# Cross-attention's first four steps by head group instead of by token tile, and the order of the prologue's loads and work

## The chip, the cores and the metric

The kernel runs on the 8 cores of one Trainium2 chip. Each core takes 4 of the 32 batch rows and nothing is exchanged between cores. The metric is the device time of the slowest core in microseconds (us), as a median over runs. The engines are named as in the profile: PE (TensorE), DVE (VectorE), ACT (ScalarE), POOL (GpSimd) and SP (SyncE, which here only issues DMAs).

## The reference, cut to what matters

Three blocks follow one another, each added to the residual stream: cross-attention, a selective scan, and attention with a mixture of experts. The change touches the first alone:

```python
def _L0_xattn_ref(x, h_ctx_kv, wq, wk, wv, wo, wk_ctx, wv_ctx, q_norm_w, k_norm_w):
    ...
    q = rms_norm((x @ wq).reshape(B, L, NUM_HEADS, HEAD_DIM), q_norm_w)
    k = rms_norm((x @ wk).reshape(B, L, NUM_KV_HEADS, HEAD_DIM), k_norm_w)
    v = (x @ wv).reshape(B, L, NUM_KV_HEADS, HEAD_DIM)
    k_ctx = rms_norm((h_ctx_kv @ wk_ctx).reshape(B, T, NUM_KV_HEADS, HEAD_DIM), k_norm_w)
    v_ctx = (h_ctx_kv @ wv_ctx).reshape(B, T, NUM_KV_HEADS, HEAD_DIM)
    ...
    return out @ wo

x = x + _L0_xattn_ref(_layernorm(x, axis=-1), ctx_2048, ...)
```

In the lines left out q and k are rotated (RoPE), the keys of the context and of x are joined, and a softmax with a causal mask over the x part weighs the values. Per core x is 4 x 64 tokens of 256 numbers, the context 4 x 128 tokens of 256; there are 16 query heads in 4 groups that share a key/value head of width 128.

## The kernel before

The 256 tokens of a core are two tiles of 128 partitions (`t` = 0, 1), and with each tile goes the context of its two batch rows. Cross-attention (`cross_attention`) runs in 8 steps; a step is one head group `g` with one tile `t`, in the order of the list `XA_ORDER`: (0,0), (1,0), (0,1), (1,1), (2,0), (3,0), (2,1), (3,1). All products are made of three passes over operands that are split in a rounded part and its rest ("high" and "low"): `w.round` on ACT (L110) makes the high part of a weight piece, `w.rest` on DVE or POOL (L115) the low part, and `x_split` and `context_split` do the same for the normalised, transposed tokens (ACT L394, DVE L510) and for the context (ACT L436, DVE L494). The products stand at L126 on PE.

A step has three products: `project_q` (6 matmuls of 512 columns from `XT` and piece q of the group), `project_context` (12 of 256 columns from `CT` and piece kv), and `project_kv` (6 of 256 columns). Their results go to two PSUM banks `J0` and `J1` in turn; a bank is written again when ACT and DVE have both read it (`refill`). After `project_q`, DVE makes three RoPE products (`rope`, L518 to L521) and ACT then squares four heads (L398). After the other two, ACT squares three heads and copies the context's values (`VC`, L413), and DVE makes the remaining products and copies (L533, L518 to L521, L542). POOL turns the sums of squares into inverse norms and scales q and k (`norms`: L682, L671, L673, L677, then L691 and the same three lines). PE transposes the scaled heads (`q_turn` L756, `k_turn` L763), which ACT and DVE copy out (L423, L548), and `scores` follow (L776). `run(s)` is the rest of a step (maxima L561 on DVE, exponentials L431 on ACT, division L555 on DVE, transposes L785, the copies `PT` by ACT L449 and by DVE L589, values, output product) and holds the projections of step s + 2.

Each engine works strictly in the order in which its instructions are written, and waits for semaphores there. Ahead of `run(0)` stands a prologue written out by hand for each engine, which holds all the projections of steps 0 and 1. Its token tile 0 is normalised first (`moments` DVE L498 and L501, `deviation` POOL L659 and L661, `normalise_tokens` DVE L505, `x_turn` PE L718). Before the change the prologue brings both head groups 0 and 1 with tile 0, so that weight pieces 0 to 3 are needed, and tile 1 is transposed and split last, just ahead of `run(0)`, whose `project_q(2)` is the first to use it.

SP loads on one queue, in order: tile 0 of x (128 KB), piece 0 (512 KB), context of tile 0 (256 KB), piece 1, four tables of 64 KB (RoPE and norm weights, which DVE combines at L625 ahead of its first `rope`), pieces 2 and 3, tile 1 of x, context of tile 1, then pieces 4 to 11 and small tables. A piece from 12 on goes to the slot of the piece 12 before it, and SP waits until the last step that uses that piece (`XA_LAST`) has read it.

Of the kernel before, what the change touches and what calls it, by code (L numbers as in the profile page):

```python
# [27 lines left out]
NT = TOKENS // P  # L28
# [10 lines left out]
NG, REP = 4, 4  # L39
# [19 lines left out]
SLOTS = 12  # L59
# [77 lines left out]
def ring(names, banks=2):  # L137

    return {name: (n % banks, n // banks) for n, name in enumerate(names)}
# [129 lines left out]

XA_ORDER = [(g, t) for pair in range(0, NG, 2) for t in range(NT) for g in (pair, pair + 1)]
XA_STEPS = len(XA_ORDER)
XA_LAST = {g: max(s for s, (group, _) in enumerate(XA_ORDER) if group == g) for g in range(NG)}
TILE0_LAST = max(s for s, (_, t) in enumerate(XA_ORDER) if t == 0)
# [9 lines left out]
def cross_attention(nc, X, xd, d, w, tables, first):  # L285
# [6 lines left out]
    with ExitStack() as ctx:  # L292
# [36 lines left out]
        ot_hi, ot_full, wo_done, x_full = sem("ot_hi"), sem("ot_full"), sem("wo_done"), sem("x_full")  # L329

        j_names = [(n, s) for s in range(XA_STEPS) for n in ("q", "ctx", "kv")]
        j_use = ring([("x", 0)] + j_names[:6] + [("x", 1)] + j_names[6:] + ["scan0", "scan1"])
        scan_banks = [J[j_use[n][0]] for n in ("scan0", "scan1")]
        t_names = [("q", 0), ("k", 0)]
        for s in range(XA_STEPS):
# [20 lines left out]
        def step(s):  # L356
            return XA_ORDER[s]

        block = ctx.enter_context(nc.Block())

        @block.sync
        def _(sp):
            x_src = xd.rearrange("(t p) n -> p t n", p=P)
            sp.dma_start(X[:, 0, :], x_src[:, 0, :]).then_inc(x_in[0], 16)
            w.load(sp, 0)
            sp.dma_start(ctx_raw[:, :, CT_TILE[0]], d["ctxT"][:, :, CT_TILE[0]]).then_inc(ctx_in[0], 16)
            w.load(sp, 1)
            for dst, src in ((cos, d["cos"]), (sin, d["sin"]), (normw[0], d["qnorm"].partition_broadcast(P)),
                             (normw[1], d["knorm"].partition_broadcast(P))):
                sp.dma_start(dst[:, :], src).then_inc(tab_in, 16)  # L370
            for j in range(2, 4):
                w.load(sp, j)
            sp.dma_start(X[:, 1, :], x_src[:, 1, :]).then_inc(x_in[1], 16)
            sp.dma_start(ctx_raw[:, :, CT_TILE[1]], d["ctxT"][:, :, CT_TILE[1]]).then_inc(ctx_in[1], 16)
            for j in range(4, SLOTS):
                w.load(sp, j)
            load_tables(sp, tables, d)
            for j in range(SLOTS, 2 * SLOTS - 1):
                name, g = XA_PIECES[j - SLOTS]
                if name == "o":  # L380
                    sp.wait_ge(wo_done, XA_LAST[g] + 1)
                else:
                    bank, before = j_use[name, XA_LAST[g]]
                    sp.wait_ge(J_full[bank], before + 1)
                w.load(sp, j)

        @block.scalar
        def _(act):
# [18 lines left out]
            def project_context(s):  # L407
                bank, n = j_use["ctx", s]
                act.wait_ge(J_full[bank], n + 1)
                kv = J[bank][:, :].rearrange("p (b n) -> p b n", b=2)  # L410
                for b in range(2):
                    square(s, 5 + b, kv[:, b, 0:HD])
                act.activation(VC[s % 3][:], kv[:, :, HD:], ACT.Copy).then_inc(J_act[bank], 1)  # L413

            def project_kv(s):
                bank, n = j_use["kv", s]
                act.wait_ge(J_full[bank], n + 1)
                square(s, 4, J[bank][:, 0:HD]).then_inc(J_act[bank], 1)

            def q_copy(s):  # L420
                bank, n = t_use["q", s]
                act.wait_ge(T_full[bank], n + 1)
                act.activation(QT[s % 2][:].rearrange("p b (h l) -> p h b l", h=REP),  # L423
                               T[bank][:, :].rearrange("p (h b l) -> p h b l", h=REP, b=2), ACT.Copy).then_inc(T_read[bank], 1)
# [9 lines left out]
            def context_split(t):  # L434
                act.wait_ge(ctx_in[t], 16)
                act.activation(CT[:, HI, :, CT_TILE[t]], ctx_raw[:, :, CT_TILE[t]], ACT.Copy).then_inc(ct_hi, 1)  # L436
# [34 lines left out]
            x_split(0)  # L471
            context_split(0)
            w.round(act, 1)
            w.round(act, 2)
            project_q(0)
            project_context(0)
            w.round(act, 3)
            project_kv(0)
            context_split(1)
            q_copy(0)  # L480
            project_q(1)
            project_context(1)
            project_kv(1)
            x_split(1)
            for s in range(XA_STEPS):
                run(s)
            first.logarithm(act)
# [3 lines left out]
        def _(dve):  # L491
# [135 lines left out]
                dve.scalar_tensor_tensor(sinw[j][:, half:], sin[:, half:], scale, normw[j][:, :half], ALU.mult, ALU.mult).then_inc(tabs, 1)  # L627
            dve.wait_ge(tabs, 2)
            project_q(0)
            w.rest(dve, 2)  # L630
            moments(1)
            project_context(0)
            project_kv(0)
            w.rest(dve, 3)
            project_q(1)
            context_split(1)
            normalise_tokens(1)
            k_copy(0)
            project_context(1)
            project_kv(1)  # L640
            maxima(0)
            x_split(1)
            for s in range(XA_STEPS):
                run(s)
            first.positive(dve, scan_banks[0])
# [4 lines left out]
        def _(pool):  # L650
# [44 lines left out]
                scaled(slice(4, 7)).then_inc(qn_full, 1)  # L695

            first.constants(pool)
            norms(0)
            deviation(1)
            norms(1)  # L700
            for s in range(XA_STEPS):
                if s < len(CONVERTED_TABLES):
# [10 lines left out]
        def _(pe):  # L713
# [126 lines left out]
            project_q(0)  # L840
            project_context(0)
            project_kv(0)
            project_q(1)
            q_turn(0)
            project_context(1)
            k_turn(0)
            project_kv(1)
            scores(0)
            x_turn(1)
            x_parts(1)  # L850
            for s in range(XA_STEPS):
                run(s)

# [866 lines left out]
```

## Time and profile before

| | us |
|---|---|
| Median of 3 runs (lowest, highest) | 326.55 (324.82, 326.66) |
| The profiled execution, its own time | 327.68 |
| Its span on the slowest core, core 7 (all cores: 319.9 to 325.8) | 325.8 |
| PE busy in the span | 269.2 (83%) |
| DVE, ACT, POOL busy in the span | 213.6, 171.9, 170.8 |

The span runs from a core's first to its last instruction. A row of a timeline gives the start in us from the span's start, the duration in us, the engine, the line, the operation with what it writes and reads, and in brackets the idle time of the engine just before it with what ended it. A window's row gives the length, each engine's busy time and instruction count, and under PEclk the granted TensorE clock as a share of full speed: 1.00 is the 2.4 GHz level and 0.50 the 1.2 GHz level.

### The profile page before, as it was taken

Reading aid. Unit: us, or ns where it says so; the run is one execution under the profiler, and the core shown is the slowest. Engines: PE = TensorE matmul, PEld = TensorE weight load, DVE = VectorE, ACT = ScalarE, POOL = GpSimd, SP = SyncE. Lnnn points to the kernel's source line nnn. Section 1 sums busy time; section 2 is a strip of 40 time slices with the busy share of each in tenths; the row PEclk is TensorE's granted clock in tenths of the full one; section 3 lists DMA queues with packets and bytes.
Section 4 is the critical chain, followed back from the end, with each engine's and each line's share of the span. In section 5 each row is a group of like instructions: output and inputs, shape, how many; then the busy total and the mean of one; then the engine's idle time right before and its main releaser. Section 6 shows DMA issues by size and latency. Waiting matters only on the chain. (4 is left out here: it accounts for less than half of the span.)

```text
span 325.8 us, 5578 instructions; the slowest of 8 cores (319.9 to 325.8 us)
## 1 busy us (share of the span) xinstructions
PE 269.2 (83%) x1922; PEld 247.3 (76%) x1922; DVE 213.6 (66%) x460; ACT 171.9 (53%) x514; POOL 170.8 (52%) x187
## 2 busy tenths in 40 slices
PE   5376987889879695866868599999999789999995
PEld 4365876679679484655647599989998579999994
DVE  3576698888888666997995434444443354776762
ACT  3164665656657268876504125455553246656631
POOL 3168567787777421556564646576553204434432
PEclk9977899999999799585555699999999999999999
DMA  6996740440243021000000020333221704555001
GB/s 165 254 344 202 160 138 17 140 148 7 65 144 93 24 64 61 7 2 0 0 3 1 0 66 0 106 111 106 84 93 54 223 6 128 167 183 156 2 0 35
DMA packets 11709, 28.98 MB, mean 89 GB/s; under 512 B 2368, under 2 KB 4672, under 8 KB 11456
## 3 DMA queue, kind: packets, MB, share of 16 engines
q1 hardware_dynamic: 10848, 26.16, 25.9%
q0 software_dynamic: 688, 2.39, 3.2%
q8 instruction: 16, 0.26, 0.3%
q14 instruction: 13, 0.11, 0.1%
q10 hardware_dynamic: 144, 0.07, 0.1%
HBM read 29.13 MB, written 0.26 MB: 90 GB/s over the span
## 5 line engine op out<-in xcount | busy, mean ns | idle before, releaser
L110 ACT ACTIVATE w_high<-w_raw 128x1024 fp32r<-128x1024 f32 (+1 forms) x53 | 50.1, 951 | 28.4 <-DMA w_raw<-w_attn_dram 13.9
L115 POOL TENSOR_TENSOR w_low<-w_raw,w_high 128x1024 fp32r<-128x1024 f32 (+1 forms) x23 | 51.3, 2232 | 14.0 <-ACT w_high L110 13.6
L1548 POOL TENSOR_TENSOR me_HH<-me_hw,me_HH 128x256 fp32r<-128x256 f32 x25 | 22.2, 887 | 37.8 <-ACT me_HH L1450 37.7
L115 DVE TENSOR_TENSOR w_low<-w_raw,w_high 128x768 fp32r<-128x768 f32 (+1 forms) x30 | 32.4, 1084 | 6.2 <-ACT w_high L110 6.1
L126 PE MATMUL sa_J<-sa_HT,w_high 128*128 128x256 f32 x128 | 26.0, 301 | 3.8 <-DVE sa_HT L1240 3.8
L682 POOL TENSOR_TENSOR xa_t<-xa_t 128x512 f32<-128x512 f32 x8 | 15.6, 1950 | 22.1 <-DVE xa_t L521 22.1
L126 PE MATMUL xa_J<-w_high,xa_XT 128*128 128x512 f32 (+1 forms) x64 | 21.8, 396 | 6.3 <-ACT xa_sq L398 4.6
L1065 PE MATMUL ss_Y<-ident,ss_cs 128*128 128x128 f32 x64 | 17.1, 422 | 8.0 <-POOL ss_cs L1032 8.0
L126 PEld LDWEIGHTS sa_J<-sa_HT,w_high 128*128 128x128 f32 x128 | 20.6, 199 | 4.0 <-DVE sa_HT L1240 4.0
L555 DVE TENSOR_SCALAR xa_PR<-xa_PR,xa_rinv 128x192 f32<-128x192 f32 x32 | 23.1, 764 | 0.6
L992 DVE TENSOR_TENSOR_SCAN ss_state<-ss_decay,ss_bx 128x512 f32<-128x512 f32 x16 | 21.7, 1354 | 2.1 <-POOL ss_bx L1021 2.1
L1032 POOL TENSOR_TENSOR ss_cs<-ss_cy 128x256 f32<-128x256 f32 x14 | 14.4, 1029 | 16.2 <-DVE ss_cy L979 16.2
L126 PE MATMUL me_ACC<-w_high,me_HH 128*128 128x256 f32 x100 | 22.4, 287 | 0.2
L1286 POOL TENSOR_TENSOR sa_PR<-sa_PR,sa_rinv 128x256 f32<-128x256 f32 x16 | 9.8, 614 | 23.8 <-DVE sa_rinv L1217 23.8
L1065 PEld LDWEIGHTS ss_Y<-ident,ss_cs 128*128 128x128 f32 x64 | 13.3, 295 | 10.9 <-POOL ss_cs L1032 10.7
L943 ACT ACTIVATE ss_decay<-si_dt,A 128x126 f32<-128x126 f32 x64 | 19.5, 387 | 2.7 <-POOL si_dt L263 2.0
L1450 ACT ACTIVATE me_HH<-me_hw 128x256 fp32r<-128x256 f32 x25 | 10.4, 417 | 18.8 <-DVE me_hw L1515 18.4
L785 PE MATMUL xa_T<-ident,xa_PR 128*128 128x128 f32 x64 | 10.5, 288 | 11.6 <-DVE xa_PR L555 11.6
L1212 DVE TENSOR_REDUCE sa_nmax<-sa_S 128x2 f32<-128x256 f32 x16 | 6.8, 425 | 19.7 <-PE sa_S L1320 19.7
L1171 ACT ACTIVATE sa_PR<-sa_S,sa_nmax 128x128 f32<-128x128 f32 x32 | 11.5, 363 | 15.6 <-DVE sa_nmax L1212 15.6
L126 PEld LDWEIGHTS xa_J<-w_high,xa_XT 128*128 128x128 f32 x64 | 12.9, 212 | 8.8 <-ACT xa_sq L398 5.0
L126 PE MATMUL me_G<-me_HT,w_high 128*128 128x256 f32 x100 | 19.0, 284 | 0.4 <-issue 0.4
(243 smaller groups left out, 913.0 us busy)
## 6 DMA issues: line engine op xcount, KB each, us to landing
w_raw<-w_attn_dram SPq DMA_DIRECT2D x28, 512.0 KB, 5.2
w_raw<-w_moe_dram SPq DMA_DIRECT2D x25, 384.0 KB, 3.7
sel_e<-sel_e_dram POOLq DMA_DIRECT2D x1, 1408.0 KB, 7.9
sel_bc<-sel_bc_dram POOLq DMA_DIRECT2D x1, 768.0 KB, 8.8
xa_ctx_raw<-ctxT_dram SPq DMA_DIRECT2D x2, 256.0 KB, 9.2
X<-x_dram SPq DMA_DIRECT2D x2, 128.0 KB, 7.3
out_dram<-X SPq DMA_DIRECT2D x1, 256.0 KB, 2.2
w_x<-xproj_dram SPq DMA_DIRECT2D x1, 160.0 KB, 13.9
```

The source lines that it names most:

```text
L110: act.activation(self.part(HI, j), self.raw(j), ACT.Copy).then_inc(self.rounded, 1)
L115: engine.tensor_tensor(self.part(LO, j), self.raw(j), self.part(HI, j), ALU.subtract).then_inc(self.ready(j)[0], 1)
L126: last = pe.matmul(out, lhs(a), rhs(b), start=start and (a, b) == THREE[0], stop=stop and (a, b) == THREE[-1], **kw)
L555: done = dve.tensor_scalar(PR[b][:, pair, :], PR[b][:, pair, :], rinv[b][:, pair:pair + 1], None, ALU.mult)
L682: pool.tensor_tensor(t1[s % 2][:, 0:4, :], t1[s % 2][:, 0:4, :], t2[s % 2][:, 0:4, :], ALU.add).then_inc(t_sum, 1)
L785: mm = pe.transpose(T[bank][:, part * 256 + pair * P:part * 256 + (pair + 1) * P], PR[b][:, pair, col:col + P], ident[:])
L943: last = act.activation(decay[q % DECAY_RING][:, m, :, 1:], inputs[t].dt[:, half, :].rearrange("p (b l) -> p b l", l=LEN)[:, :, 1:], ACT.E ...
L992: dve.tensor_tensor_scan(state[q % RING][:].rearrange("p m t -> p (m t)"), decay[q % DECAY_RING][:].rearrange("p m b l -> p (m b l)"), bx[ ...
L1032: pool.tensor_tensor(cs[q % RING][:], cy[q % RING][:, 0:2, :], cy[q % RING][:, 2:4, :], ALU.add).then_inc(cs_full, 1)
L1065: mm = pe.matmul(Y[:, t, half, :], cs[q % RING][:, m, :], ident[:], start=False, stop=q % PER_HALF == PER_HALF - 1 and m == 1, skip_group_ ...
L1171: last = act.activation(PR[h % 2][:, t, :], S[h % 2][:, t * P:(t + 1) * P], ACT.Exp, bias=nmax[h % 2][:, t:t + 1], accum_out=rsum[h % 2][: ...
L1548: pool.tensor_tensor(HH[i % 2][:, LO], hw[i % 2][:], HH[i % 2][:, HI], ALU.subtract).then_inc(hh_full, 1)
```

## The change

`XA_ORDER` becomes (0,0), (0,1), (1,0), (1,1), followed by the same four steps as before. Steps 0 and 1 are then head group 0 with both tiles, so the prologue needs weight pieces 0 and 1 and both tiles; pieces 2 and 3 are first used in `run(0)`. The rest follows from that. SP loads tile 1 of x and its context ahead of pieces 2 and 3. The bank ring has ("x", 1) after three projections instead of six. On ACT the rounding of piece 2 goes from a place ahead of `project_q(0)` to one behind `context_split(1)`, that of piece 3 to a place ahead of `project_kv(1)`, and `x_split(1)` comes ahead of `context_split(1)`. On DVE `normalise_tokens(1)`, `context_split(1)` and `x_split(1)` come ahead of `project_q(1)`, and the rests of pieces 2 and 3 later. On POOL `deviation(1)` comes ahead of `norms(0)`. On PE `x_turn(1)`, `q_turn(0)` and the wait for the split tile stand ahead of `project_q(1)`. The number of instructions of each engine that compute stays the same. `XA_LAST[0]` falls from 2 to 1, so that SP may load pieces 12, 13 and 16 one step earlier; the last step with tile 0 stays step 5.

```diff
--- before.py
+++ after.py
@@ -269,7 +269,7 @@
 
 
 
-XA_ORDER = [(g, t) for pair in range(0, NG, 2) for t in range(NT) for g in (pair, pair + 1)]
+XA_ORDER = [(0, 0), (0, 1), (1, 0), (1, 1), (2, 0), (3, 0), (2, 1), (3, 1)]
 XA_STEPS = len(XA_ORDER)
 XA_LAST = {g: max(s for s, (group, _) in enumerate(XA_ORDER) if group == g) for g in range(NG)}
 TILE0_LAST = max(s for s, (_, t) in enumerate(XA_ORDER) if t == 0)
@@ -329,7 +329,7 @@
         ot_hi, ot_full, wo_done, x_full = sem("ot_hi"), sem("ot_full"), sem("wo_done"), sem("x_full")
 
         j_names = [(n, s) for s in range(XA_STEPS) for n in ("q", "ctx", "kv")]
-        j_use = ring([("x", 0)] + j_names[:6] + [("x", 1)] + j_names[6:] + ["scan0", "scan1"])
+        j_use = ring([("x", 0)] + j_names[:3] + [("x", 1)] + j_names[3:] + ["scan0", "scan1"])
         scan_banks = [J[j_use[n][0]] for n in ("scan0", "scan1")]
         t_names = [("q", 0), ("k", 0)]
         for s in range(XA_STEPS):
@@ -368,11 +368,9 @@
             for dst, src in ((cos, d["cos"]), (sin, d["sin"]), (normw[0], d["qnorm"].partition_broadcast(P)),
                              (normw[1], d["knorm"].partition_broadcast(P))):
                 sp.dma_start(dst[:, :], src).then_inc(tab_in, 16)
-            for j in range(2, 4):
-                w.load(sp, j)
             sp.dma_start(X[:, 1, :], x_src[:, 1, :]).then_inc(x_in[1], 16)
             sp.dma_start(ctx_raw[:, :, CT_TILE[1]], d["ctxT"][:, :, CT_TILE[1]]).then_inc(ctx_in[1], 16)
-            for j in range(4, SLOTS):
+            for j in range(2, SLOTS):
                 w.load(sp, j)
             load_tables(sp, tables, d)
             for j in range(SLOTS, 2 * SLOTS - 1):
@@ -471,17 +469,17 @@
             x_split(0)
             context_split(0)
             w.round(act, 1)
-            w.round(act, 2)
             project_q(0)
             project_context(0)
-            w.round(act, 3)
             project_kv(0)
+            x_split(1)
             context_split(1)
+            w.round(act, 2)
             q_copy(0)
             project_q(1)
             project_context(1)
+            w.round(act, 3)
             project_kv(1)
-            x_split(1)
             for s in range(XA_STEPS):
                 run(s)
             first.logarithm(act)
@@ -627,19 +625,19 @@
                 dve.scalar_tensor_tensor(sinw[j][:, half:], sin[:, half:], scale, normw[j][:, :half], ALU.mult, ALU.mult).then_inc(tabs, 1)
             dve.wait_ge(tabs, 2)
             project_q(0)
-            w.rest(dve, 2)
             moments(1)
             project_context(0)
+            normalise_tokens(1)
             project_kv(0)
-            w.rest(dve, 3)
+            context_split(1)
+            x_split(1)
+            w.rest(dve, 2)
             project_q(1)
-            context_split(1)
-            normalise_tokens(1)
             k_copy(0)
             project_context(1)
             project_kv(1)
             maxima(0)
-            x_split(1)
+            w.rest(dve, 3)
             for s in range(XA_STEPS):
                 run(s)
             first.positive(dve, scan_banks[0])
@@ -695,8 +693,8 @@
                 scaled(slice(4, 7)).then_inc(qn_full, 1)
 
             first.constants(pool)
+            deviation(1)
             norms(0)
-            deviation(1)
             norms(1)
             for s in range(XA_STEPS):
                 if s < len(CONVERTED_TABLES):
@@ -840,14 +838,14 @@
             project_q(0)
             project_context(0)
             project_kv(0)
+            x_turn(1)
+            q_turn(0)
+            x_parts(1)
             project_q(1)
-            q_turn(0)
             project_context(1)
             k_turn(0)
             project_kv(1)
             scores(0)
-            x_turn(1)
-            x_parts(1)
             for s in range(XA_STEPS):
                 run(s)
 
```

On PE, between `project_kv(0)` and `project_context(1)`; `xa_qn0` holds the scaled heads of step 0, `xa_xn` the normalised tokens, `xa_T0` and `xa_J0`, `xa_J1` are PSUM banks. Before:

```order
L126 MATMUL xa_J1<-w_high,xa_XT 128x256
L126 MATMUL xa_J0<-w_high,xa_XT 128x512
L126 MATMUL xa_J0<-w_low,xa_XT 128x512
L126 MATMUL xa_J0<-w_high,xa_XT 128x512 x2
L126 MATMUL xa_J0<-w_low,xa_XT 128x512
L126 MATMUL xa_J0<-w_high,xa_XT 128x512
L756 MATMUL xa_T0<-ident,xa_qn0 128x128 x4
L126 MATMUL xa_J1<-w_high,xa_CT 128x256
```

After:

```order
L126 MATMUL xa_J1<-w_high,xa_XT 128x256
L716 MATMUL xa_J0<-ident,xa_xn 128x128 x2
L754 MATMUL xa_T0<-ident,xa_qn0 128x128 x4
L126 MATMUL xa_J1<-w_high,xa_XT 128x512
L126 MATMUL xa_J1<-w_low,xa_XT 128x512
L126 MATMUL xa_J1<-w_high,xa_XT 128x512 x2
L126 MATMUL xa_J1<-w_low,xa_XT 128x512
L126 MATMUL xa_J1<-w_high,xa_XT 128x512
L126 MATMUL xa_J0<-w_high,xa_CT 128x256
```

Both transposes now stand ahead of the second `project_q`, which goes to the other bank.

On DVE, from what follows the first `rope` to the first row of the second; `xa_CT` is the split context, `xa_XT` the split tile, `xa_t10` and `xa_t20` RoPE products of step 0, `xa_t11` of step 1. Before:

```order
L115 TENSOR_TENSOR w_low<-w_raw,w_high 128x1024
L498 BN_STATS xa_stats<-X 128x6
L500 MEMSET xa_scrap 128x1
L501 BN_AGGR xa_mv<-xa_stats 128x2
L533 TENSOR_TENSOR xa_t10<-xa_J0,xa_normw1 128x256
L518 TENSOR_TENSOR xa_t10<-xa_J1,xa_cosw1 128x128
L519 TENSOR_TENSOR xa_t20<-xa_J1,xa_sinw1 128x64
L521 TENSOR_TENSOR xa_t20<-xa_J1,xa_sinw1 128x64
L542 COPY xa_VS0<-xa_J1 64x128 x2
L115 TENSOR_TENSOR w_low<-w_raw,w_high 128x1024
L518 TENSOR_TENSOR xa_t11<-xa_J0,xa_cosw0 128x512
```

After:

```order
L499 BN_AGGR xa_mv<-xa_stats 128x2
L531 TENSOR_TENSOR xa_t10<-xa_J0,xa_normw1 128x256
L503 TENSOR_SCALAR xa_xn<-X,xa_mv,xa_rstd 128x256
L516 TENSOR_TENSOR xa_t10<-xa_J1,xa_cosw1 128x128
L517 TENSOR_TENSOR xa_t20<-xa_J1,xa_sinw1 128x64
L519 TENSOR_TENSOR xa_t20<-xa_J1,xa_sinw1 128x64
L540 COPY xa_VS0<-xa_J1 64x128 x2
L492 TENSOR_TENSOR xa_CT<-xa_ctx_raw,xa_CT 128x2x256
L508 TENSOR_TENSOR xa_XT<-xa_J0,xa_XT 128x2x128
L115 TENSOR_TENSOR w_low<-w_raw,w_high 128x1024
L516 TENSOR_TENSOR xa_t11<-xa_J1,xa_cosw0 128x512
```

The first rest of a weight piece here moved from the front of this stretch to its end; the normalised tile, the context's and the tile's split stand between the two `rope`s.

On ACT, from the rounding behind the first context split to step 1's values; `xa_ss0` and `xa_ss1` are the sums of squares of steps 0 and 1, `xa_VC1` step 1's context values. Before:

```order
L110 ACTIVATE w_high<-w_raw 128x1024 x2
L398 ACTIVATE xa_sq,xa_ss0<-xa_J1 128x128 x4
L398 ACTIVATE xa_sq,xa_ss0<-xa_J0 128x128 x2
L413 ACTIVATE xa_VC0<-xa_J0 128x256
L110 ACTIVATE w_high<-w_raw 128x1024
L398 ACTIVATE xa_sq,xa_ss0<-xa_J1 128x128
L436 ACTIVATE xa_CT<-xa_ctx_raw 128x2x256
L423 ACTIVATE xa_QT0<-xa_T0 128x4x2x64
L398 ACTIVATE xa_sq,xa_ss1<-xa_J0 128x128 x4
L398 ACTIVATE xa_sq,xa_ss1<-xa_J1 128x128 x2
L413 ACTIVATE xa_VC1<-xa_J1 128x256
L398 ACTIVATE xa_sq,xa_ss1<-xa_J0 128x128
```

After:

```order
L396 ACTIVATE xa_sq,xa_ss0<-xa_J1 128x128
L392 ACTIVATE xa_XT<-xa_J0 128x2x128
L434 ACTIVATE xa_CT<-xa_ctx_raw 128x2x256
L110 ACTIVATE w_high<-w_raw 128x1024
L421 ACTIVATE xa_QT0<-xa_T0 128x4x2x64
L396 ACTIVATE xa_sq,xa_ss1<-xa_J1 128x128 x4
L396 ACTIVATE xa_sq,xa_ss1<-xa_J0 128x128 x2
L411 ACTIVATE xa_VC1<-xa_J0 128x256
L110 ACTIVATE w_high<-w_raw 128x1024
L396 ACTIVATE xa_sq,xa_ss1<-xa_J1 128x128
```

The roundings of pieces 2 and 3 moved from around step 0's squares to either side of step 1's.

## Rows read from the trace of the kernel before

**Rows 1.** The cores' spans and mean granted clock.
```profile
core 1: 323.6 us, clock 0.926
...
core 5: 324.5 us, clock 0.895
...
core 7: 325.8 us, clock 0.905
```

**Rows 2.** Waits of core 7, 0 to 50 us: in total, times, longest.
```profile
PE xa_J L126 <- ACT xa_sq L398: 4.6, 2, 4.2
```

**Rows 3.** Timeline of ACT, core 7: the rounding of piece 2.
```profile
16.13 1.06 ACT L110 ACTIVATE w_high<-w_raw 128x1024 fp32r<-128x1024 f32 x1 [5.22 <-DMA w_raw<-w_attn_dram]
```

**Rows 4.** Timeline of DVE, core 7: first rope's end, a rest, step 0's copy.
```profile
14.22 0.41 DVE L521 TENSOR_TENSOR xa_t<-xa_J,xa_sinw 128x256 f32<-128x256 f32 x1
17.22 1.23 DVE L115 TENSOR_TENSOR w_low<-w_raw,w_high 128x1024 fp32r<-128x1024 f32 x1 [2.58 <-ACT w_high L110]
...
37.27 0.69 DVE L589 COPY xa_PT<-xa_T 128x512 f32<-128x512 f32 x1
```

**Rows 5.** Timeline of DVE, core 5, from the tables to step 0's copy.
```profile
14.78 0.29 DVE L625 SCALAR_TENSOR_TENSOR xa_cosw<-xa_cos,xa_normw 128x128 f32<-128x128 f32 x1 [2.21 <-DMA xa_normw<-knorm_dram]
...
16.78 0.41 DVE L521 TENSOR_TENSOR xa_t<-xa_J,xa_sinw 128x256 f32<-128x256 f32 x1
...
19.55 0.41 DVE L498 BATCH_NORM_STATS2 xa_stats<-X 128x6 f32<-128x256 f32 x1
20.00 0.18 DVE L501 BATCH_NORM_AGGREGATE xa_mv<-xa_stats 128x2 f32<-128x6 f32 x1
...
21.30 0.58 DVE L542 COPY xa_VS<-xa_J 64x128 f32<-64x128 f32 x2
...
23.52 0.69 DVE L518 TENSOR_TENSOR xa_t<-xa_J,xa_cosw 128x512 f32<-128x512 f32 x1
...
29.72 0.56 DVE L561 TENSOR_REDUCE xa_nmax<-xa_S 128x2 f32<-128x384 f32 x1
...
31.91 0.17 DVE L552 RECIPROCAL xa_rinv<-xa_rsum 128x2 f32<-128x2 f32 x1 [0.38 <-ACT xa_PR L431]
...
35.92 0.69 DVE L589 COPY xa_PT<-xa_T 128x512 f32<-128x512 f32 x1
```

**Rows 6.** Timeline of DVE, core 1: first rope's end, step 0's copy.
```profile
17.53 0.41 DVE L521 TENSOR_TENSOR xa_t<-xa_J,xa_sinw 128x256 f32<-128x256 f32 x1
...
36.66 0.69 DVE L589 COPY xa_PT<-xa_T 128x512 f32<-128x512 f32 x1
```

**Rows 7.** Timeline of POOL, core 0: `deviation(1)` and the q part of `norms(1)`.
```profile
22.01 0.18 POOL L659 TENSOR_TENSOR xa_rstd<-xa_mv,xa_lneps 128x1 f32<-128x1 f32 x1
...
25.45 1.04 POOL L677 TENSOR_TENSOR xa_qn<-xa_t,xa_rs 128x512 f32<-128x512 f32 x1
```

**Rows 8.** Timeline of PE, core 0: the second `project_q`, first scores.
```profile
16.16 0.47 PE L126 MATMUL xa_J<-w_high,xa_XT 128*128 128x512 f32 x1 [0.32 <-issue]
...
17.40 0.40 PE L126 MATMUL xa_J<-w_high,xa_XT 128*128 128x512 f32 x1
...
24.78 0.88 PE L776 MATMUL xa_S<-xa_KT,xa_QT 128*128 128x192 f32 x2 [1.42 <-issue]
```

**Rows 9.** Timeline of PE, core 5: the second `project_q`, then `q_turn(0)`.
```profile
20.59 0.77 PE L126 MATMUL xa_J<-w_high,xa_XT 128*128 128x512 f32 x1 [0.20 <-issue]
...
23.29 1.05 PE L756 MATMUL xa_T<-ident,xa_qn 128*128 128x128 f32 x4
```

**Rows 10.** Timeline of ACT, core 5: a rounding, a kv square, step 1's values.
```profile
19.33 1.10 ACT L110 ACTIVATE w_high<-w_raw 128x1024 fp32r<-128x1024 f32 x1
20.43 0.28 ACT L398 ACTIVATE xa_sq<-xa_J 128x128 f32<-128x128 f32 x1
...
26.43 0.42 ACT L413 ACTIVATE xa_VC<-xa_J 128x256 f32<-128x256 f32 x1
```

**Rows 11.** Window of core 0 that begins just after the clock fell.
```profile
25.00:28.30 3.30, 3.30 (x13) 3.30 (x13) 1.51 (x7) 0.00 (x0) 3.06 (x6) 0.50 0.94 289
```

## The prediction

> **What bounds the kernel now.** I read the cores' spans first, since the metric is the slowest core: core 7 has 325.8 us, core 5 324.5, core 1 323.6 [rows 1]. A term counts only as far as it moves the last of these. Then the waits of the first 50 us, which is where the change lies, and the timelines of the engines there. On core 7 PE waits 4.2 us at one stroke for ACT's squares [rows 2], and the reason stands in ACT's timeline: ACT sits idle for 5.22 us until piece 2 lands, and rounds it from 16.13 to 17.19 [rows 3], while the first `rope` on DVE, whose end would have let ACT square step 0's q, was over at 14.22 + 0.41 = 14.63 [rows 4]. The piece is not needed by the work that stands behind it. That is 2.56 us of step 0 on core 7.
>
> I measure the prologue between two marks that both kernels have: R, the end of the first `rope` (nothing ahead of R is changed), and P, the start of DVE's copy of step 0's second half (L589), behind which the steps run as before. Core 7: R 14.63, P 37.27, so 22.64 [rows 4]. Core 5: R 16.78 + 0.41 = 17.19, P 35.92, so 18.73 [rows 5]. Core 1: R 17.53 + 0.41 = 17.94, P 36.66, so 18.72 [rows 6]. The three are slow for different reasons: cores 5 and 1 get their tables late (DVE waits 2.21 us for them on core 5 [rows 5]) and run well from there, core 7 has its tables early and loses time behind R. The change can only alter P - R.
>
> **The change part by part.** Behind R the new order is one chain, and I add it up.
>
> R to the second `project_q`. `moments(1)` begins at R, since ahead of it the rest of piece 2 is gone: from L498 to the end of L501 is 20.00 + 0.18 - 19.55 = 0.63 [rows 5]. POOL now does `deviation(1)` ahead of `norms(0)`; the same two pieces stand one behind the other on core 0 before, from 22.01 to 25.45 + 1.04 = 26.49, so 4.48 [rows 7]. With 0.1 to pick up, the scaled heads are there at R + 5.2. `q_turn(0)` follows, 0.70 to 1.05 (the row at 23.29 lasts 1.05 [rows 9]; 0.70 is my estimate of it at full clock, by the ratio of the two `project_q` below). So the second `project_q` begins at about R + 6.2. Beside this chain DVE normalises tile 1 and splits context and tile; I estimate that it ends within 0.2 of the same time, as it waits for the same POOL instructions, and for ACT's two splits. Before, this product began on core 5 at 20.59 [rows 9], R + 3.4, since its tokens had long been split: here the change costs 2.8.
>
> The product itself: 23.29 - 20.59 = 2.70 at half clock [rows 9], 17.40 + 0.40 - 16.16 = 1.64 at full clock [rows 8]. These are the two ends for this term, 1.06 apart.
>
> Then, by core 5: from the second `rope` to the copy of step 1's values 26.43 + 0.42 - 23.52 = 3.33 [rows 5, 10]. Behind it ACT now rounds piece 3: 20.43 - 19.33 = 1.10 to the next instruction [rows 10]. From the kv square that follows to DVE's last copy 21.30 + 0.58 - 20.43 = 1.45 [rows 5, 10]. Two maxima, 2 x 0.56 = 1.12 [rows 5]. DVE's rest of piece 3, which stands there now: 1.23 [rows 4]; the exponentials run under most of it, and I count it whole because the division behind it is DVE's. From the division to the copy L589, unchanged: 35.92 - 31.91 = 4.01 [rows 5]. With 0.05 for the hand-over to DVE:
>
> 6.2 + 2.70 + 0.05 + 3.33 + 1.10 + 1.45 + 1.12 + 1.23 + 4.01 = 21.2, or 20.1 at full clock.
>
> So P - R becomes 20.1 to 21.2 on every core, whatever piece 2 does. Against that: core 5 18.73 (+1.4 to +2.5), core 1 18.72 (+1.4 to +2.5), core 7 22.64 (-2.5 to -1.4). What goes is the wait for piece 2 on ACT, and `x_turn(1)` with its split between the scores and `project_q(2)`; what comes late next is tile 1 itself, which DVE, POOL, PE and ACT hand round four times ahead of the second `project_q`.
>
> Which clock? In the stretch from `project_kv(0)` to the second `project_q`, about four us, PE would have only the two small transposes. On core 0 the clock had fallen at 25.0 (0.50 until 28.3, [rows 11]), and the gap in front of the scores that were running then was 1.42 [rows 8]: gaps of that size, with little between, were enough. I take the half clock, 21.2.
>
> The Trainium skill, "TensorE: Matmul & The Clock Gate", section "HAM oscillation — how this bites in real kernels", ties the slow clock to long gaps in which PE does nothing, and no single gap of the new order would be long. By it the sum would be 20.1 and the change worth 0.1 on the slowest core; core 0's rows speak against it.
>
> The rest costs nothing that I can find. Tile 1 and its context (384 KB) take the place of pieces 2 and 3 on SP's queue. On core 7 piece 2 (512 KB) landed by 16.13 [rows 3], so the smaller load should be there by then; that bounds the delay of `moments(1)` by 1.5 there, and core 7 has 1.4 to spare. Pieces 2 and 3 land later by that load, and are rounded later than R + 4 and R + 12. Earlier loads of pieces 12, 13 and 16 only fill time in which SP waits. The 6 steps behind keep their instructions.
>
> The spans: core 5 324.5 + 2.5 = 327.0, core 1 323.6 + 2.5 = 326.1, core 7 325.8 - 1.4 = 324.4. The slowest is now core 5, 1.2 above the old slowest. The profiled execution took 327.68 (span and 1.9 around it) and would take 328.9; it lay 1.1 over the median of the runs, so for the median I say 326.55 + 1.2 = 327.8. About 1% is what a measurement of this kernel can tell from no change, and this is 0.4%.
>
> **The rivals.**
>
> Faster: in the timed runs the tables land early everywhere, so that the slowest core is one like core 7, held by piece 2. For it: core 7 was the slowest here, by 1.3. Against it: with core 7 cured, cores 5 and 1 stand right behind, and they lose. Without such cores: 326.55 - 1.4 = 325.2, with the full clock 326.55 - 2.5 = 324.1.
>
> No change: the full clock lasts through the second `project_q`. Core 5 then gets 324.5 + 1.4 = 325.9, the time 326.7. For it speaks that the second `project_q` on core 0 ran at full speed [rows 8]; against it that PE had been busier ahead of that one.
>
> Slower: the half clock lasts, through step 1's context product and step 0's. Each has 12 matmuls of 256 columns, as many columns as the 6 of 512 in `project_q`, so 1.06 each: 327.8 + 2.1 = 329.9. It decides if PE waits long enough between the scores and the first transposes of step 0, which now stand behind the rest of piece 3. For it: PE has nothing to do while maxima, exponentials and division run, once `project_q(2)` is done. Against it: `project_q(2)`, 1.64 to 2.70 long, fills the front of that gap.
>
> **How the numbers follow.** Forecast 0.5, no change by full clock 0.2, faster 0.15, slower 0.15. The range 324.4 to 330.2 leaves out the far ends of the faster case and some of the slower one; the forecast's own is 326.7 to 328.9. Faster by over 1% (below 323.3) needs the faster case and luck with the clock: 0.07. Slower by over 1% (above 329.8) is the slower case: 0.15. Within 1%: 0.78.
>
> **What would show it.** In the changed kernel: ACT squares step 0's q right behind R; the second `project_q` begins 5.9 to 6.4 behind R, with the window's granted clock at 0.50; P - R is 20 to 21.5 on every core, and its spread, 3.9 us before between cores 5 and 7, is under 1.5; the slowest core is one with late tables. Wrong if the second `project_q` starts at R + 5 or earlier, if tile 1 lands behind R on a core that was slow, or if P - R falls under 18.7 on cores like 5: then the gain is real.

## The result, and the profile after

The changed kernel took 328.46 us (median of 4 runs, 328.11 to 332.61) beside 325.69 us of the kernel before (4 runs): ratio 1.0106, 95% interval 1.0064 to 1.0148. Run again later beside 23 runs of before, it took 327.44 us (12 runs) against 326.58: ratio 1.0032, interval 1.0000 to 1.0063. So it is slower, by 0.3 to 1.1%; the two intervals just miss each other, the second rests on more runs and just reaches no change, while the mean span of the cores, below, is clear of it. The ratios compare fast runs alone and are not the quotients of the medians beside them. The forecast was 327.8, that is + 0.4%.

First the cores of the changed kernel in its profiled run (328.42 us):

```profile
core 0: 326.5 us, clock 0.900
core 1: 324.0 us, clock 0.910
...
core 6: 324.7 us, clock 0.921
```

The timeline of ACT on core 0, the slowest, answers to [rows 3, 10]:

```profile
14.49 0.28 ACT L396 ACTIVATE xa_sq<-xa_J 128x128 f32<-128x128 f32 x1 [3.62 <-DVE xa_t L519]
...
18.66 1.05 ACT L110 ACTIVATE w_high<-w_raw 128x1024 fp32r<-128x1024 f32 x1
...
26.52 0.42 ACT L411 ACTIVATE xa_VC<-xa_J 128x256 f32<-128x256 f32 x1
26.79 1.10 ACT L110 ACTIVATE w_high<-w_raw 128x1024 fp32r<-128x1024 f32 x1
27.73 0.32 ACT L396 ACTIVATE xa_sq<-xa_J 128x128 f32<-128x128 f32 x1
```

What ACT waits for ahead of step 0's squares is now the `rope`, no weight piece: the 5.22 us of [rows 3] are gone. Between R and P no engine waits for a load, on any core and in either profile of this kernel. Piece 2 is rounded at 18.66 and piece 3 at 26.79, between step 1's values and its last square. DVE on the same core, beside [rows 4, 5]:

```profile
14.04 0.41 DVE L519 TENSOR_TENSOR xa_t<-xa_J,xa_sinw 128x256 f32<-128x256 f32 x1
14.37 0.41 DVE L496 BATCH_NORM_STATS2 xa_stats<-X 128x6 f32<-128x256 f32 x1
...
18.79 1.36 DVE L492 TENSOR_TENSOR xa_CT<-xa_ctx_raw,xa_CT 128x512 fp32r<-128x512 f32 x1 [0.51 <-ACT xa_CT L434]
20.18 0.42 DVE L508 TENSOR_TENSOR xa_XT<-xa_J,xa_XT 128x256 fp32r<-128x256 f32 x1
...
23.62 0.69 DVE L516 TENSOR_TENSOR xa_t<-xa_J,xa_cosw 128x512 f32<-128x512 f32 x1 [1.89 <-PE xa_J L126]
...
28.64 0.58 DVE L540 COPY xa_VS<-xa_J 64x128 f32<-64x128 f32 x2
29.26 1.02 DVE L559 TENSOR_REDUCE xa_nmax<-xa_S 128x2 f32<-128x384 f32 x2
30.20 1.22 DVE L115 TENSOR_TENSOR w_low<-w_raw,w_high 128x1024 fp32r<-128x1024 f32 x1
31.33 0.16 DVE L550 RECIPROCAL xa_rinv<-xa_rsum 128x2 f32<-128x2 f32 x1
...
36.52 0.69 DVE L587 COPY xa_PT<-xa_T 128x512 f32<-128x512 f32 x1 [1.03 <-PE xa_T L783]
```

R is 14.04 + 0.41 = 14.45 and P 36.52, so P - R is 22.07. `moments(1)` begins at R without a wait, so tile 1 had landed. From R to 20.60 DVE and its partners hand tile 1 round; the maxima, the rest of piece 3 and the division then stand end to end. PE on core 0, and its windows at the two places where the clock is low:

```profile
17.38 0.44 PE L716 MATMUL xa_J<-ident,xa_xn 128*128 128x128 f32 x2 [0.72 <-DVE xa_xn L503]
19.65 1.11 PE L754 MATMUL xa_T<-ident,xa_qn 128*128 128x128 f32 x4 [1.84 <-POOL xa_qn L675]
20.66 0.80 PE L126 MATMUL xa_J<-w_high,xa_XT 128*128 128x512 f32 x1
...
32.49 1.12 PE L783 MATMUL xa_T<-ident,xa_PR 128*128 128x128 f32 x4 [2.17 <-DVE xa_PR L553]
```

```profile
19.65:23.40 3.75, 3.75 (x11) 2.88 (x12) 2.05 (x3) 0.65 (x2) 3.55 (x4) 0.50 1.01 333
32.30:35.80 3.50, 3.31 (x16) 3.31 (x17) 3.15 (x8) 1.95 (x10) 1.71 (x2) 0.51 0.77 115
```

The second `project_q` begins at R + 6.21 with the clock at 0.50. The second window is a second spell at the 1.2 GHz level, in step 0's context product.

The marks on all cores, read from the timelines in the same way (means over 8 cores):

| | R | second `project_q` behind R | P - R (lowest, highest) | P |
|---|---|---|---|---|
| before | 15.27 | 2.5 to 5.1 | 19.70 (18.57, 22.63) | 34.97 |
| after, first profile | 14.93 | 6.20 to 6.22 | 21.26 (20.96, 22.07) | 36.19 |
| after, second profile | 14.85 | 6.20 to 6.22 | 21.26 (20.78, 22.27) | 36.11 |

### The profile page after: what moved, and what is told of

Read it like the earlier page. It is cut to its first block and busy times, and to the rows that moved or that the text cites. A ratio compares the mean times of both kernels' runs of the same rounds, so it can differ in the third digit from the quotient of the medians.

```text
span 326.5 us, 5578 instructions; the slowest of 8 cores (321.9 to 326.5 us)
## 1 busy us (share of the span) xinstructions
PE 271.1 (83%) x1922; PEld 249.8 (77%) x1922; DVE 214.0 (66%) x460; ACT 172.1 (53%) x514; POOL 170.8 (52%) x187
## 5 line engine op out<-in xcount | busy, mean ns | idle before, releaser
L990 DVE TENSOR_TENSOR_SCAN ss_state<-ss_decay,ss_bx 128x512 f32<-128x512 f32 x16 | 22.4, 1401 | 2.1 <-POOL ss_bx L1019 2.1
L1063 PE MATMUL ss_Y<-ident,ss_cs 128*128 128x128 f32 x64 | 16.2, 405 | 8.2 <-POOL ss_cs L1030 8.2
L396 ACT ACTIVATE xa_sq<-xa_J 128x128 f32<-128x128 f32 x56 | 14.8, 283 | 12.6 <-DVE xa_t L519 10.4
L783 PEld LDWEIGHTS xa_T<-ident,xa_PR 128*128 128x128 f32 x64 | 7.2, 145 | 16.5 <-DVE xa_PR L553 16.5
```

The source lines that it names most:

```text
L396: return act.activation(sq[:, head, :], src, ACT.Square, scale=HD ** -0.5, accum_out=ss[s % 2][:, head, :])
L783: mm = pe.transpose(T[bank][:, part * 256 + pair * P:part * 256 + (pair + 1) * P], PR[b][:, pair, col:col + P], ident[:])
L990: dve.tensor_tensor_scan(state[q % RING][:].rearrange("p m t -> p (m t)"), decay[q % DECAY_RING][:].rearrange("p m b l -> p (m b l)"), bx[ ...
L1063: mm = pe.matmul(Y[:, t, half, :], cs[q % RING][:, m, :], ident[:], start=False, stop=q % PER_HALF == PER_HALF - 1 and m == 1, skip_group_ ...
```

## The experiments

Three theories stood at the start. A: tile 1, handed between DVE, POOL, PE and ACT ahead of the second `project_q`, makes the prologue longer. B: the half clock does it. C: the new order of the loads does it. The roundings and rests of piece 3, which the change puts on the chain, became a fourth, D. Medians and ratios in one table; "cores" is the mean span of the 8 cores over the runs of the comparison, less that of before beside them, which wavers less than the slowest core does; its 95% interval, worked out from the single runs, is about 0.3 to 0.4 to either side. P - R is the mean of the 8 cores in the profile.

| kernel | us (before beside it) | ratio, 95% | cores | P - R |
|---|---|---|---|---|
| e9: changed, again | 327.44 (326.58) | 1.0032 (1.0000, 1.0063) | +1.59 | 21.26 |
| e1: warm PE | 327.03 (326.09) | 1.0031 (0.9998, 1.0064) | +1.28 | 20.45 |
| e2: loads alone | 326.33 (326.09) | 1.0025 (0.9987, 1.0063) | +0.82 | 20.11 |
| e3: tile 1 ahead of R | 324.51 (326.09) | 0.9947 (0.9913, 0.9980) | -1.00 | 16.93 |
| e4: before, piece 2 later | 325.55 (326.09) | 0.9974 (0.9940, 1.0007) | -0.15 | 19.17 |
| e7: piece 3 early | 325.87 (326.15) | 1.0008 (0.9974, 1.0042) | +0.13 | 19.91 |
| e8: e1 and e7 | 325.82 (326.15) | 1.0003 (0.9970, 1.0035) | -0.15 | 19.38 |
| e5: e3, tables on ACT's queue | 327.18 (326.15) | 1.0025 (0.9990, 1.0060) | +0.84 | 17.07 |
| e6: before, tables on ACT's queue | 327.43 (326.15) | 1.0028 (0.9990, 1.0067) | +1.06 | 19.53 |
| e10: e3, rest of piece 2 earlier | 324.32 (326.58) | 0.9923 (0.9897, 0.9949) | -1.28 | 16.50 |

**e1: the clock.** Matmuls whose results nobody uses fill PE's gaps ahead of both transposes:

```diff
+            keep_warm(pe, S[0].rearrange("p a n -> p (a n)"), ident, 3)
             x_turn(1)
+            keep_warm(pe, S[0].rearrange("p a n -> p (a n)"), ident, 7)
             q_turn(0)
```

> The changed kernel with idle matmuls on PE (3 ahead of x_turn(1), 7 ahead of q_turn(0), into a score bank that is not yet in use), so that PE is busy up to the second project_q. If the half clock of that product is a term of its own, it takes about 1.65 us in place of 2.7, and P - R falls from 21.0 to about 19.9 on every core, 1 us less in time. If the clock hides behind the hand-over of tile 1, P - R stays at 20.8 to 21.0 and the time with it.

The product of core 1, its first row and its window:

```profile
19.79 0.50 PE L126 MATMUL xa_J<-w_high,xa_XT 128*128 128x512 f32 x1 [0.35 <-DVE xa_XT L508]
```

```profile
19.79:21.44 1.65, 1.65 (x8) 1.39 (x9) 1.08 (x1) 0.29 (x1) 1.61 (x1) 1.00 1.00 335
```

At full clock it takes 1.65 instead of 2.93, yet it begins no earlier (R + 6.2 on seven cores): PE now waits 0.35 for DVE's split of tile 1. P - R is 19.7 on the two cores that stay at full clock, but five others have a spell at half clock later, between 31 and 36 us, and stand at 20.4 to 20.9. On core 7 the filling matmuls themselves ran long, the product began at R + 6.96, and P - R is 20.4. So the 1.28 us are real where they last and are mostly given back where the clock falls behind them. The mean of the cores fell by about 0.3 (+1.59 to +1.28, and by 0.28 from e7 to e8), which these runs can't tell from nothing. B costs 1.28 on the chain in the profile; what it costs in time is at most a part, not the whole.

**e2: the loads.** Before, with tile 1 and its context ahead of pieces 2 and 3 on SP, nothing else:

```diff
-            for j in range(2, 4):
-                w.load(sp, j)
             sp.dma_start(X[:, 1, :], ...)
             ...
-            for j in range(4, SLOTS):
+            for j in range(2, SLOTS):
```

> The kernel before with the loads of the changed one alone: tile 1 and its context ahead of pieces 2 and 3. If the loads cost the time, this is as slow as the changed kernel or slower, 1% over before. My theory (the hand-over of tile 1 costs it) expects only a later piece 2, by about 1.2 us: P - R grows by up to 1.2 on cores where ACT waits for piece 2 already and by less elsewhere, so 0 to 1.2 us in time, and the second project_q still starts within 5 us of R.

```profile
16.33 1.06 ACT L110 ACTIVATE w_high<-w_raw 128x1024 fp32r<-128x1024 f32 x1 [5.30 <-DMA w_raw<-w_attn_dram]
```

Piece 2 lands later while ACT still waits for it ahead of the squares: 5.30 us here on core 0, whose P - R is 22.84. The mean of P - R rose by 0.4, the cores by 0.8. On this core and on core 3 the second `project_q` began later than the expected R + 5 (its second matmul stands at R + 5.7 and R + 6.2). Under the changed order of ACT nothing waits there any more, so C isn't what costs there; it costs only with ACT's old order.

**e3: tile 1 handed round ahead of R.** In the changed kernel tile 1 is loaded ahead of the tables; its moments, normalisation and transpose stand ahead of the first `rope`, and the transpose goes to the free bank `S[1]`. The rest follows, and two moves of it matter below: `q_turn(0)` goes behind the second `project_q`, and ACT's rounding of piece 3 goes behind step 1's last square, off the chain. The core of the edit on DVE:

```diff
+            moments(1)
             w.rest(dve, 1)
+            normalise_tokens(1)
             dve.wait_ge(tab_in, 4 * 16)
 ...
             project_q(0)
-            moments(1)
+            x_split(1)
             project_context(0)
-            normalise_tokens(1)
             project_kv(0)
             context_split(1)
-            x_split(1)
-            w.rest(dve, 2)
             project_q(1)
             k_copy(0)
+            w.rest(dve, 2)
```

> The changed kernel with tile 1's hand-over ahead of R: its load goes ahead of the tables, its moments, deviation, normalisation and transpose run beside the waits for piece 1 and the tables, its transpose has a score bank of its own, and the two weight rests stand where DVE waits anyway. If the hand-over behind R is what costs, the second project_q begins at R + 2.5 to R + 3, P - R falls to 16 to 17.5, and the time lies 1 to 3 us under the kernel before. R may grow by up to 0.4 through the 128 KB ahead of the tables. If other things hold the prologue (the loads, the clock), P - R stays above 19.

The second `project_q` begins at R + 2.7 on most cores and P - R is 16.56 to 17.50: 4.3 us less than in the changed kernel. 3.5 of it is the earlier start; the rest comes from the other moves, the rounding of piece 3 among them (0.55 by e7). A holds, for the hand-over of tile 1 together with `q_turn(0)`, which leave the front of the product at once. Part of it is paid ahead of R, which rose from 14.93 to 16.41 in the mean. On three cores DVE waits for the tables, in front of which tile 1's 128 KB now stand; on the other five it doesn't, and what stands ahead of the tables there is tile 1's own normalisation with its wait for POOL. DVE on core 0 and then on core 1:

```profile
15.68 0.29 DVE L636 SCALAR_TENSOR_TENSOR xa_cosw<-xa_cos,xa_normw 128x128 f32<-128x128 f32 x1 [1.68 <-DMA xa_normw<-knorm_dram]
```

```profile
12.49 0.41 DVE L509 TENSOR_SCALAR xa_xn<-X,xa_mv,xa_rstd 128x256 f32<-128x256 f32 x1 [0.73 <-POOL xa_rstd L670]
```

What stays is the first version that beats the kernel before.

**e4: the wait for piece 2 by itself.** Before, with ACT's rounding and DVE's rest of piece 2 moved behind step 0's q and context work, and the old order of steps:

```diff
-            w.round(act, 2)
             project_q(0)
             project_context(0)
+            w.round(act, 2)
```

> The kernel before with one edit: ACT rounds piece 2 behind the squares of step 0's q and context instead of ahead of them, and DVE makes its rest behind project_context(0). It takes away the 4 us wait of PE on cores where piece 2 is late, and costs other cores about 1 us, since the rounding no longer falls into ACT's idle time ahead of R. P - R 19 to 20.2 on all cores; the time between 1 us less and no change. A rival that sees the gain of the change in this wait expects 2 us less.

P - R is 19.13 to 19.28 on every core: the spread of 4.1 is gone and the cores above 20 with it, but the cores that were at 18.6 to 18.7 pay up to 0.6, since the rounding now stands on their chain. Taken away in this form, with that price, the wait is worth 0.5 in the mean of P - R, and not to be told from nothing in the time (0.9974). Without the price it would be at most 1.1, as if every core stood where the fastest did before (19.70 less 18.57): an estimate from the marks.

**e7 and e8: piece 3 off the chain.** e7 is the changed kernel with the rounding of piece 3 right behind that of piece 2, and the rest behind the rest; e8 has the warm PE as well:

```diff
             w.round(act, 2)
+            w.round(act, 3)
 ...
-            w.round(act, 3)
             project_kv(1)
 ...
             w.rest(dve, 2)
+            w.rest(dve, 3)
 ...
             maxima(0)
-            w.rest(dve, 3)
```

> The changed kernel with the rounding of piece 3 on ACT and its rest on DVE right behind those of piece 2, where both engines wait for the second project_q anyway. By my sum the first is 1.10 and the second up to 1.23 on the chain: P - R falls from 21.0 to between 18.7 and 19.3, the time by about 2 us. If the second project_q alone sets the chain, P - R stays near 21.

> e1_warm and the edit of e7_rests_early together. If the terms add, P - R is 17.5 to 18.2 on cores without a half clock behind the scores and about 1.1 more on the others, and the time is 0.5 to 2 us under the kernel before. If they hide one another, P - R is the better of the two, 18.7 or more.

DVE in the changed kernel on core 1, one of the five without a second spell in the first profile:

```profile
23.43 0.69 DVE L516 TENSOR_TENSOR xa_t<-xa_J,xa_cosw 128x512 f32<-128x512 f32 x1 [1.89 <-PE xa_J L126]
...
29.07 1.02 DVE L559 TENSOR_REDUCE xa_nmax<-xa_S 128x2 f32<-128x384 f32 x2
30.01 1.22 DVE L115 TENSOR_TENSOR w_low<-w_raw,w_high 128x1024 fp32r<-128x1024 f32 x1
31.14 0.16 DVE L550 RECIPROCAL xa_rinv<-xa_rsum 128x2 f32<-128x2 f32 x1
...
35.22 0.69 DVE L587 COPY xa_PT<-xa_T 128x512 f32<-128x512 f32 x1
```

e7 on core 2, ACT, then DVE, then PE:

```profile
27.41 0.28 ACT L396 ACTIVATE xa_sq<-xa_J 128x128 f32<-128x128 f32 x1 [0.28 <-PE xa_J L126]
```

```profile
28.28 0.58 DVE L540 COPY xa_VS<-xa_J 64x128 f32<-64x128 f32 x2
28.89 1.02 DVE L559 TENSOR_REDUCE xa_nmax<-xa_S 128x2 f32<-128x384 f32 x2
30.44 0.17 DVE L550 RECIPROCAL xa_rinv<-xa_rsum 128x2 f32<-128x2 f32 x1 [0.52 <-ACT xa_PR L429]
...
34.62 0.68 DVE L587 COPY xa_PT<-xa_T 128x512 f32<-128x512 f32 x1
```

```profile
31.70 0.66 PE L783 MATMUL xa_T<-ident,xa_PR 128*128 128x128 f32 x4 [1.19 <-DVE xa_PR L553]
```

P - R fell to 19.91 in the mean, 0.6 above the 19.3 that was expected at most. In e8 it is 19.1 to 19.2 on seven cores: the terms do not add to the 17.5 to 18.2 of its first case, but it lies above the 18.7 of its second. The cores came from + 1.59 to + 0.13 over before, and the time is no longer to be told from it: with D gone, the net loss is gone. Of the 1.35 in the mean of P - R, 1.0 is the chain itself (20.97 to 19.98 on most cores), and 0.3 is the second spell, which no core of e7 has. In the two profiles of the changed kernel and in e1 PE waits 2.1 to 2.2 for step 0's division on every core, and behind that wait the granted clock is 0.50 to 0.60 on 3, 3 and 5 of 8 cores. In e7, and on the seven cores of e8, PE waits 1.0 to 1.2 there, and the clock is 1.00 on all 8 cores of both. The shortfall shows in the two brackets: with the rounding out of ACT's way, the last square waits 0.28 for PE; with the rest out of DVE's way, the division waits 0.52 for the exponentials. Of the 1.10 and 1.23 put down for the two instructions, only 0.55 (first maxima from R + 14.8 to R + 14.25) and 0.42 (maxima to P, from 29.07 to 35.22 on core 1 of the changed kernel, from 28.89 to 34.62 here) come back. The rest of the sum lay beside other work.

**e5 and e6: tables on another queue.** The four tables are issued from ACT's queue instead of SP's, in e3 and in the kernel before:

```diff
-            for dst, src in ((cos, d["cos"]), ...):
-                sp.dma_start(dst[:, :], src).then_inc(tab_in, 16)
 ...
             act.dma_start(ident[:], d["ident"]).then_inc(tables["ident_in"], 16)
+            for dst, src in ((cos, d["cos"]), ...):
+                act.dma_start(dst[:, :], src).then_inc(tab_in, 16)
```

> e3_tile1_early with the four tables issued from ACT's queue ahead of its first table load instead of from SP's, where tile 1's load had pushed them back. If R is set by the tables' place on SP's queue, R falls from 16.4 (mean of the cores) to 15 or less, P - R stays at 16.8, and the time lies 2 to 3.5 us under the kernel before. If R is set by the transfers as a whole, R stays at 16 and the time is that of e3_tile1_early.

> The kernel before with the tables alone moved to ACT's queue: what R is worth by itself. P - R keeps its spread from 18.6 to 22.6, and the late tables (R of 17 to 18) go, so R is 15 or less; the time is 0 to 1.5 us under before. If e5_tile1_tables gains from the tables alone, this gains as much as it does.

Both missed. ACT's rounding of piece 1 and the last table with the time from its issue to its landing, on core 0 of e3 and then of e5:

```profile
10.80 1.06 ACT L110 ACTIVATE w_high<-w_raw 128x1024 fp32r<-128x1024 f32 x1 [1.09 <-DMA w_raw<-w_attn_dram]
```

```profile
xa_normw<-knorm_dram SPq DMA_DIRECT2D x1, 64.0 KB, 10.2
```

```profile
13.80 1.06 ACT L110 ACTIVATE w_high<-w_raw 128x1024 fp32r<-128x1024 f32 x1 [2.80 <-DMA w_raw<-w_attn_dram]
```

```profile
xa_normw<-knorm_dram ACTq DMA_DIRECT2D x1, 64.0 KB, 12.2
```

The last table was issued 2.9 us earlier (2.63 instead of 5.50) and took 12.2 us to land instead of 10.2, so it came only 0.9 earlier. Piece 1 was 3 us later on this core, 1.1 in the mean of the cores (and 1.6 from before to e6). The second queue gives no more room, it only lets the tables run beside what they used to stand behind. R rose from 16.41 to 17.90 (e3 to e5) and from 15.27 to 16.19 (before to e6). The first 16 us are bound by what is loaded, and an order there moves a wait from one tensor to another.

**e9 and e10.** e9 is the changed kernel once more; e10 is e3 with the rest of piece 2 ahead of `k_copy(0)`:

```diff
             project_q(1)
+            w.rest(dve, 2)
             k_copy(0)
-            w.rest(dve, 2)
```

> The changed kernel itself once more, for a second profile and more rounds. In the first profile the prologue (R to P) took 21.26 us in the mean of the cores, 1.56 more than before, but the slowest core, core 0, also lost 2.4 us to its own average behind P (290.0 against 287.5). Theory one, the loss is the longer prologue: P - R again 20.9 to 22.1 on every core, the second project_q 6.2 behind R, mean of P about 36.0, and the time 1.1 to 2.8 us over before (ratio 1.003 to 1.009). Theory two, the slowest core's bad luck with the clock behind P makes a good part of it regularly: again a core with over 289.5 behind P sets the end, and the ratio stays at 1.010 or above.

> The kernel in which tile 1 is handed round ahead of R, with one move more: DVE makes the rest of piece 2 ahead of the copy of step 0's turned keys, in a gap of 1.2 us, instead of behind it. If DVE's chain from that copy to the maxima is what sets step 0's softmax there, as its timeline shows without a gap, P - R falls from 16.9 to 15.7 to 16.3 on every core and the time to 323.4 to 324.4 (ratio 0.991 to 0.994). If the scores or the exponentials set it, P - R stays within 0.3 of 16.9 and the ratio at 0.995 or above.

e9 gives the first theory's marks, but for 0.1 to 0.2 at either end of P - R, and its ratio, 1.0032, is that theory's too; but the slowest core was again one with a long stretch behind P (core 3: P 36.21, 289.2 from there to its end, the mean of the cores 286.5):

```profile
core 3: 325.4 us, clock 0.906
core 4: 325.2 us, clock 0.905
```

e10 has the lowest ratio here, 324.32 us and 0.9923 of before, as expected, though its interval overlaps that of e3. It gained 0.4 in P - R, less than the 0.6 to 1.2 expected. On core 1 the chain is at DVE's rope instead:

```profile
21.99 0.69 DVE L527 TENSOR_TENSOR xa_t<-xa_J,xa_cosw 128x512 f32<-128x512 f32 x1 [0.93 <-PE xa_J L126]
22.59 0.41 DVE L528 TENSOR_TENSOR xa_t<-xa_J,xa_sinw 128x256 f32<-128x256 f32 x1
22.93 0.41 DVE L530 TENSOR_TENSOR xa_t<-xa_J,xa_sinw 128x256 f32<-128x256 f32 x1
23.26 1.21 DVE L115 TENSOR_TENSOR w_low<-w_raw,w_high 128x1024 fp32r<-128x1024 f32 x1
```

The second `project_q` ran 2.90 at half clock there, DVE waited 0.93 for it, and P - R was 16.75; on core 3, where it took 1.63, P - R was 15.89.

## Why the prediction came out as it did

The direction and the range were right, the size within the second measurement and 0.7% short of the first. By the prediction's own steps:

- **What bounded the prologue, and what goes.** Right: ACT's squares follow R, and the stall of core 7 is gone. Its worth on the mean core was small (e4).
- **R to the second `project_q`: 6.2.** 6.20 to 6.22 on all 8 cores, in both profiles. What sets it at full clock is DVE's split of the tile (e1), which the prediction had put within 0.2 of `q_turn`.
- **The product at half clock: 2.70.** The clock was 0.50 and it took 2.93 on most cores, 2.58 and 2.62 on two. The 2.70 runs from the product's start to that of `q_turn`, the 1.64 beside it from start to end; read to the end, the half-clock product of core 5 is 0.2 longer. So the two ends lie 1.28 apart (e1) and not 1.06, and DVE's `rope` began 2.97 behind the product's start on core 1, where 2.75 was put down. The Trainium skill, "TensorE: Matmul & The Clock Gate", section "HAM oscillation — how this bites in real kernels", ties a slow clock to long stretches without work on PE. No wait of PE on core 0 from R to this product is longer than 1.84 us, and the clock was low. e1, which fills those waits, ran at full clock. The rows decide: several short gaps with a little work between them were enough.
- **The sum: 21.2.** Measured 20.97 on the cores with one spell, 21.26 in the mean. Step by step on core 1, with what was put down in brackets: 6.21 (6.2) to the product, 2.97 (2.75) to the `rope`, 3.32 (3.33) to the values' end, 0.79 (1.10) to the last square, 1.50 (1.45) to the last copy, 0.97 (1.12) for the maxima, 1.13 (1.23) for the rest, 4.08 (4.01) from the division. The errors are small and in part cancel. What was mis-sized is the meaning of two terms: the rounding and the rest of piece 3 do lie on the chain with 1.10 and 1.23, but "I count it whole" made them look like 2.3 us that the new place costs. Taking both out gave 1.0 (e7), as other work comes due right behind them.
- **The clock stays low no longer than that.** Missed in part. The mechanism of the slower rival took place at step 0's context product, on 3 of 8 cores in either profile: PE waited 2.17 for the division there on core 0, the clock was 0.51, and P - R grew to 21.6 to 22.3 on the three cores, by 0.6 to 1.3, past the 20 to 21.5 that the prediction gave for every core. The prediction held that `project_q(2)` would fill that gap; it left over 2 us of it on all 8 cores. With the wait at 1.0 to 1.2 (e7, e8) the spell stays away. Why it comes on some cores and not on the others is open.
- **The slowest core is one with late tables.** Missed. R was at most 16.26 in the two profiles, where cores 5 and 1 had had 17.19 and 17.94 before. The slowest was core 0, with R 14.45, a second spell (P - R 22.07) and 290.0 from P to the end (the mean of the cores 287.5); in the second profile it was core 3, by its 289.2 behind P. That the forecast of + 1.2 on the slowest core stands so near the + 1.0 of the second measurement (1.0032) is therefore partly luck: what the profiles show is + 1.56 in P - R on the mean core (21.26 less 19.70), and the runs give + 1.59 for the span. P itself lies only 1.1 to 1.2 later in the profiles, since R was 0.3 to 0.4 later in the single profile of before. Five other profiles with the same loads ahead of R have it at 14.5 to 15.2, so this is taken for chance, which is not shown.
- **The rest costs nothing.** Right as far as seen: tile 1 was there at R, and the mean from P to the end is 287.5 and 286.5, beside 287.7 before.

So the chain of causes is: the change removes a wait worth 0.5 to 1.1 in the mean; it makes tile 1's hand-over, with `q_turn(0)`, a part of the chain (A: 3.5 of the 4.3 that come back in e3, with 1.5 paid in R); it puts piece 3's two operations on it (D: 1.5 on the mean core, the second spells included); and it lets the clock fall at the second `project_q` (B: 1.28 on the chain, 0.3 on the mean core, which is within the scatter). These do not add up to 1.6 one by one, since each hides part of another. Open stays why the two measurements differ (1.0106 and 1.0032); the first has 4 runs on each side. Also open is what makes single cores take 289 to 290 us behind P, in this kernel and in others.

## What to carry to other kernels

When a wait is removed by a new order, write down what the order now makes consecutive across engines: here four hand-overs of one tile cost more than the wait. Price an operation that is put on a chain by what comes due if it is not there, not by its duration. Compare the mean over cores as well as the slowest one: the mean told 1.6 us from nothing where the slowest core's medians left it near the edge.

## What the runs showed of the hardware

A DVE subtraction of 128x512 with both inputs in SBUF (the split of the context) lasted 1.36 us on core 0 of the changed kernel beside POOL's scaling (L675, 18.56 to 19.60; 1.11 to 1.36 on the 8 cores) and 0.69 where POOL was idle, as in e3:

```profile
9.75 0.69 DVE L498 TENSOR_TENSOR xa_CT<-xa_ctx_raw,xa_CT 128x512 fp32r<-128x512 f32 x1 [0.17 <-ACT xa_CT L440]
```

```profile
11.84 0.18 POOL L668 TENSOR_TENSOR xa_rstd<-xa_mv,xa_lneps 128x1 f32<-128x1 f32 x1 [5.43 <-DVE xa_mv L505]
```

The Trainium skill, "SBUF — State Buffer", section "Who interferes with whom", says that a DVE instruction with two SBUF inputs contends with a GpSimd instruction that reads SBUF; these rows agree. On core 0 of the kernel before, where the split began first (at 20.68, POOL's L677 at 20.85), it took 0.68, and POOL's scaling of 128x384 took 1.20 instead of the 0.83 of other cores. The split stands ahead of the second `project_q`, so POOL's work lengthens the path that ends last in e1 by an estimated 0.7 (1.36 there on seven cores, less 0.69); no run takes it away.

A second DMA queue did not speed up the first 16 us (e5, e6): with the tables on ACT's queue, the last of them took 12.2 us to land instead of 10.2 on core 0, and piece 1 on SP's queue was rounded 1.1 to 1.6 us later in the mean of the cores.
